# Projections of the last attention stage as three fp16 products instead of one fp32 product

### What is the reference?

```python
def _L1_conv_ref(inputs, Wq, bq, Wk, bk, Wv, bv, gamma):
    f = jnp.einsum('bhwc,cd->bhwd', inputs, Wq) + bq      # 128 -> 16
    g = jnp.einsum('bhwc,cd->bhwd', inputs, Wk) + bk      # 128 -> 16
    h = jnp.einsum('bhwc,cd->bhwd', inputs, Wv) + bv      # 128 -> 128
    ...
    s = jnp.einsum('bnd,bmd->bnm', f, g)
    beta = jax.nn.softmax(s, axis=-1)
    o = jnp.einsum('bnm,bmc->bnc', beta, h)
    return gamma * o.reshape(B, H, W, Cc) + inputs
```

### What was edited?

The weights of the three projections are loaded as one tensor, scaled by 16 and split into a high and a low fp16 part (ScalarE in step 1, GpSimd in step 2). ScalarE now writes the turned sum of each chunk as a high fp16 part; a new VectorE instruction per chunk, `low_of_x2`, reads PSUM again and writes the low part, after which PSUM is free. Each projection is three fp16 products added up in PSUM. The scale is undone in the exponential and in the values' scale; a further small VectorE instruction scales a bias.

```diff
@@ -85,9 +86,11 @@
         fc2_ws = sb("fc2_ws", [128, HBLK, DIM])
         fc2_w16 = sb("fc2_w16", [128, 2, SPLIT, DIM], F16)
         cols = sb("cols", [128, 2])
-        fg_w = sb("fg_w", [128, 128])
+        fgv_w = sb("fgv_w", [128, 2 * DIM])
+        fgv_ws = sb("fgv_ws", [128, 2 * DIM])
+        fgv_w16 = sb("fgv_w16", [128, 2, 2 * DIM], F16)
+        fg_bs = sb("fg_bs", [128, 1])
         fg_b = sb("fg_b", [128, 2])
-        wv = sb("wv", [128, DIM])
         bv = sb("bv", [128, 2, DIM])
         ln_const = sb("ln_const", [128, 3, TPC])
         mask_max = sb("mask_max", [128, 1])
...
@@ -313,6 +320,8 @@
                 if in_range(c, -2):
                     low_of_a(c + 2, u)
                 if c == FIRST_CHUNK - 1:
+                    pool.wait_ge(fgv_hi, 1)
+                    pool.tensor_tensor(fgv_w16[:, 1], fgv_ws[:], fgv_w16[:, 0], ALU.subtract).then_inc(fgv_lo, 1)
                     pads()
                 if c >= FIRST_CHUNK:
                     if c == FIRST_CHUNK:
...
@@ -430,6 +439,7 @@
 
                 if c == FIRST_CHUNK and slot in (0, 2):
                     h = slot // 2
+                    pe.wait_ge(fgv_lo, 1)
                     pe.wait_ge(x2_done, h + 1)
                     wait(pe, fg_ready, h)
                     project_fg(pe, 0, h)
...
@@ -582,6 +592,13 @@
                 dve.tensor_tensor(y_t[:, u, 1, :], ps[:, YT_BANK, :], y_t[:, u, 0, :], ALU.subtract)\
                     .then_inc(l2_ready, 1)
 
+            def low_of_x2(c):
+
+                dve.wait_ge(x2_hi, c + 1)
+                part = slice(c * CHUNK, c * CHUNK + CHUNK)
+                dve.scalar_tensor_tensor(out=x2_16[:, 1, part], in0=ps[:, OUT_BANK, :], scalar=cols[:, 0:1],
+                                         in1=x2_16[:, 0, part], op0=ALU.add, op1=ALU.subtract).then_inc(x2_done, 1)
+
             def first_maxima():
 
                 dve.wait_ge(half_max, 2 * BT)
...
@@ -632,6 +649,8 @@
                 first_batch(c, 0)
                 if in_range(c, 1):
                     hidden(c - 1, 1)
+                if in_range(c, 2) and c <= CHUNKS:
+                    low_of_x2(c - 2)
                 first_batch(c, 1)
                 if in_range(c, 1):
                     hidden(c - 1, 2)
...
@@ -702,14 +721,14 @@
             def turned_x2(c):
 
                 act.wait_ge(x2_turned, c + 1)
-                act.activation(x2_all[:, c * CHUNK:c * CHUNK + CHUNK], ps[:, OUT_BANK, :], ACT.Identity,
-                               bias=cols[:, 0:1]).then_inc(x2_done, 1)
+                act.activation(x2_16[:, 0, c * CHUNK:c * CHUNK + CHUNK], ps[:, OUT_BANK, :], ACT.Identity,
+                               bias=cols[:, 0:1]).then_inc(x2_hi, 1)
 
             def first_batch(c, slot):
 
                 if c == FIRST_CHUNK and slot in (0, 2):
                     if slot == 0:
-                        act.wait_ge(pads_set, PADS + 2)
+                        act.wait_ge(pads_set, PADS + 3)
                     high_rows(act, 0, slot // 2)
                 if c == CHUNKS:
                     if slot < 2:
...
@@ -742,6 +761,10 @@
                     high_of_a(c + 2, u)
                 if in_range(c, 0):
                     high_of_y(c, u)
+                if isinstance(c, int) and c == 1:
+                    act.activation(fgv_ws[:], fgv_w[:], ACT.Copy, scale=LSCALE).then_inc(fgv_scaled, 1)
+                    act.wait_ge(fgv_scaled, 1)
+                    act.activation(fgv_w16[:, 0], fgv_ws[:], ACT.Copy).then_inc(fgv_hi, 1)
 
             def early(left):
                 if left == 5:
...
@@ -1410,21 +1433,24 @@
         def v_bank(b, h):
             return (PRJ_BANK, YT_BANK)[h] if b == 0 else AUX
 
-        def tokens(b, first, count):
-            return x2_all[:, b * NB + first:b * NB + first + count]
+        TERMS = ((0, 0), (0, 1), (1, 0))
+
+        def tokens(part, b, first, count):
+            return x2_16[:, part, b * NB + first:b * NB + first + count]
 
         def project_fg(pe, b, h):
-            pe.matmul(ps[:, fg_bank(b, h), :], fg_w[:], tokens(b, 512 * h, 512), start=True, stop=True)\
-                .then_inc(fg_done, 1)
-
-        def four_tiles(pe, b, h, bank, right):
+            for n, (ws, xs) in enumerate(TERMS):
+                last = pe.matmul(ps[:, fg_bank(b, h), :], fgv_w16[:, ws, 0:DIM], tokens(xs, b, 512 * h, 512),
+                                 start=(n == 0), stop=(n == 2))
+            last.then_inc(fg_done, 1)
+
+        def project_v(pe, b, h):
             for k in range(4):
-                last = pe.matmul(ps[:, bank, 128 * k:128 * k + 128], tokens(b, 512 * h + 128 * k, 128), right,
-                                 start=(k == 0), stop=True, skip_group_check=True)
-            return last
-
-        def project_v(pe, b, h):
-            four_tiles(pe, b, h, v_bank(b, h), wv[:]).then_inc(v4_done, 1)
+                for n, (xs, ws) in enumerate(TERMS):
+                    last = pe.matmul(ps[:, v_bank(b, h), 128 * k:128 * k + 128],
+                                     tokens(xs, b, 512 * h + 128 * k, 128), fgv_w16[:, ws, DIM:2 * DIM],
+                                     start=(k == 0 and n == 0), stop=(n == 2), skip_group_check=True)
+            last.then_inc(v4_done, 1)
 
         def turn_maxima(pe, b, bank):
 
...
@@ -1439,7 +1465,8 @@
             dve.wait_ge(pads_set, PADS)
             dve.scalar_tensor_tensor(out=gbv[:], in0=bv[:, 0], scalar=cols[:, 1:2], in1=bv[:, 1], op0=ALU.mult,
                                      op1=ALU.add).then_inc(pads_set, 1)
-            dve.tensor_scalar(fg_bm[:], fg_b[:, 0:1], fg_b[:, 1:2], None, ALU.mult).then_inc(pads_set, 1)
+            dve.tensor_scalar(fg_bs[:], fg_b[:, 0:1], LSCALE, None, ALU.mult).then_inc(pads_set, 1)
+            dve.tensor_scalar(fg_bm[:], fg_b[:, 0:1], fg_b[:, 1:2], LSCALE, ALU.mult, ALU.mult).then_inc(pads_set, 1)
 
         def rows_of(dve, b, h):
 
...
@@ -1448,7 +1475,7 @@
             if b == 3:
                 dve.wait_ge(st4_done, BT)
             dve.scalar_tensor_tensor(out=xr[:, b % 3, 512 * h:512 * h + 512], in0=ps[:, fg_bank(b, h), :],
-                                     scalar=fg_b[:, 0:1], in1=fgh[:, count % 2, :], op0=ALU.add,
+                                     scalar=fg_bs[:], in1=fgh[:, count % 2, :], op0=ALU.add,
                                      op1=ALU.subtract).then_inc(fg_ready, 1)
 
         def low_values(dve, b, h):
...
@@ -1718,6 +1745,8 @@
                     maxima_turned(dve, b + 1, AUX)
                 for k in maxima_of_step(T)[:1]:
                     maximum(k)
+                if T == 0:
+                    mlp_dve(dve)[3](CHUNKS - 1)
                 if b < B:
                     if n in (2, 3) and b + 2 < B:
                         rows_of(dve, b + 2, n - 2)
...
@@ -1752,7 +1781,8 @@
                 b, n = T // BT, T % BT
                 act.wait_ge(st4_done, T + 1)
                 wait_low(act, T - E_BUFS)
-                act.activation(e4[:, T % E_BUFS, :], two(ST4), ACT.Exp).then_inc(exp4_done, 1)
+                act.activation(e4[:, T % E_BUFS, :], two(ST4), ACT.Exp, scale=1.0 / (LSCALE * LSCALE))\
+                    .then_inc(exp4_done, 1)
                 if T == 0:
                     mlp_act(act)[4](CHUNKS - 1)
                 if n == 1 and b >= 1:
```

More of the change, by code:

```diff
@@ L41 @@
 VSCALE = 16.0
+LSCALE = 16.0
 ROWS = 32
@@ L208, in build @@
         REST = ((fc1_w, "fc1_w"), (fc1_b, "fc1_b"), (fc2_w, "fc2_w"), (proj_b, "proj_b"),
-                (cols, "cols"), (fg_w, "fg_w"), (fg_b, "fg_b"), (wv, "wv"), (bv, "bv"))
+                (cols, "cols"), (fgv_w, "fgv_w"), (fg_b, "fg_b"), (bv, "bv"))
         REST_LOADS = 16 * len(REST)
@@ L234, in build @@
         x2_done = sem("x2_done")
+        x2_hi = sem("x2_hi")
+        fgv_scaled = sem("fgv_scaled")
+        fgv_hi = sem("fgv_hi")
+        fgv_lo = sem("fgv_lo")
         pads_set = sem("pads_set")
@@ L292, in shift @@
                 pool.wait_ge(x2_turned, c + 1)
-                pool.wait_ge(pads_set, PADS + 2)
+                pool.wait_ge(pads_set, PADS + 3)
                 rows = x_all[:, c * TPC:c * TPC + TPC]
@@ L671, in bias @@
                     .then_inc(fc1_b_ready, 1)
-            return body, early, bias
+            return body, early, bias, low_of_x2
         def mlp_act(act):
@@ L1336, in build @@
         until_mlp.close()
-        x2_all = sb("x2_all", [128, TOK])
+        x2_16 = sb("x2_16", [128, 2, TOK], F16)
         sg = sb("sg", [128, 2, CHUNK])
@@ L1458, in low_values @@
                                      in0=ps[:, v_bank(b, h), :].rearrange("p (n d) -> p n d", n=4),
-                                     scalar=VSCALE, in1=val[:, b % 2, 0, 4 * h:4 * h + 4, 0:DIM],
+                                     scalar=VSCALE / LSCALE, in1=val[:, b % 2, 0, 4 * h:4 * h + 4, 0:DIM],
                                      op0=ALU.mult, op1=ALU.subtract).then_inc(v4_ready, 1)
@@ L1482, in high_values @@
```

(9 more changed lines are left out.)

### Where does the old version spend its time?

One profiled execution on the slowest core, in us unless ns is written; L12 is line 12 of the kernel. 1 busy time (PEld: TensorE's weight loads), 2 busy tenths in 40 slices (PEclk: granted clock), 3 DMA queues, 4 the chain that ended last, 5 costly groups with the idle time before them and its releaser, 6 DMA issues.

```text
span 391.5 us, 12541 instructions
## 1 busy us (share of the span) xinstructions
PE 350.5 (90%) x4900; PEld 229.4 (59%) x4900; DVE 300.3 (77%) x818; ACT 273.9 (70%) x447; POOL 274.8 (70%) x326
## 2 busy tenths in 40 slices
PE   2668999899999999998979989999997999999993
PEld 0334665555666666665746655566555675767673
DVE  6758988788888888889785668787766778697433
ACT  2466988887877788887664365443567788878892
POOL 7476966677777677799565867766536687788842
PEclk9999999999999999999699999999999999999998
DMA  6701100111011011110000010000010102010012
GB/s 195 242 22 29 30 22 22 31 29 30 23 32 32 26 27 28 29 29 17 2 3 2 0 28 2 2 1 3 2 26 3 29 2 67 15 40 18 22 35 59
DMA packets 15596, 12.29 MB, mean 31 GB/s; under 512 B 3991, under 2 KB 14136, under 8 KB 15544
## 3 DMA queue, kind: packets, MB, share of 16 engines
q1 hardware_dynamic: 14208, 11.03, 9.8%
q10 hardware_dynamic: 1336, 0.54, 0.5%
HBM read 4.22 MB, written 2.10 MB: 16 GB/s over the span
## 4 chain that ended last, share of the span: by engine, by line
PE 60%; DVE 17%; ACT 5%; DMA 5%; issue 5%; SPq 3%; POOL 3%; POOLq 0%; ACTq 0%; DVEq 0%
PE ps L359 8%; PE ps L1580 7%; PE ps L911 6%; DMA k_t<-qk_t 5%; PE ps L939 5%; PE ps L993 4%; PE ps L932 4%; PE ps L901 3%; PE ps L920 3%; SPq L871 3%; PE ps L379 3%; PE ps L903 2%; DVE mx L1676 2%; PE ps L1422 2%; PE ps L375 2%
## 5 line engine op out<-in xcount | busy, mean ns | idle before, releaser
L1297 POOL TENSOR_TENSOR p_lo<-e_buf,p_hi 128x1024 f16<-128x1024 f32 x32 | 68.2, 2131 | 6.7 <-ACT p_hi L1153 4.7
L1787 POOL TENSOR_TENSOR el<-e,eh 128x1024 f16<-128x1024 f32 x28 | 59.6, 2132 | 17.6 <-ACT eh L1766 17.3
L1289 POOL TENSOR_TENSOR rot<-ta,tb 128x256 f32<-128x256 f32 x32 | 23.3, 728 | 38.0 <-DVE tb L1084 37.2
L359 PE MATMUL ps<-y_t,fc_w 128*128 128x512 f16 x192 | 46.2, 380 | 2.5 <-DVE hid L532 1.1
L1111 DVE TENSOR_REDUCE ps<-ps 128x16 f32<-128x1024 f32 x32 | 39.4, 1233 | 7.4 <-PE ps L920 6.5
L911 PE MATMUL ps<-mask,identb 128*128 128x512 bf16 x128 | 39.8, 393 | 6.0 <-DMA k_t<-qk_t 5.9
L1223 ACT ACTIVATE e_buf<-ps 128x1024 f32<-128x1024 f32 x32 | 32.7, 1023 | 14.5 <-PE ps L932 14.3
L288 POOL TENSOR_TENSOR hl<-hid,hh 128x512 f16<-128x512 f32 x24 | 27.6, 1157 | 19.7 <-DVE yn L569 10.6
L1580 PE MATMUL ps<-val,eh 128*128 128x129 f16 x512 | 36.5, 220 | 2.2 <-DVE ob L1710 1.6
L1580 PEld LDWEIGHTS ps<-val,eh 128*128 128x128 f16 x512 | 31.2, 98 | 12.0 <-issue 8.8
L1755 ACT ACTIVATE e<-ps 128x1024 f32<-128x1024 f32 x32 | 32.6, 1020 | 7.9 <-PE ps L1569 7.6
(11 more groups left out here) (166 smaller groups left out, 1005.4 us busy)
## 6 DMA issues: line engine op xcount, KB each, us to landing
k_t<-qk_t SPq DMA_DIRECT2D x126, 32.0 KB, 1.9
x_all<-in_x SPq DMA_DIRECT2D x8, 256.0 KB, 4.5
out<-ob SPq DMA_DIRECT2D x8, 192.0 KB, 2.1
yr<-xr SPq DMA_DIRECT2D x16, 64.0 KB, 2.0
mask_f<-in_mask SPq DMA_DIRECT2D x1, 512.0 KB, 3.8
fc_w<-in_fc_w SPq DMA_DIRECT2D x1, 512.0 KB, 5.9
out<-ob SPq DMA_DIRECT2D x4, 128.0 KB, 2.1
fc_w<-in_fc_w SPq DMA_DIRECT2D x1, 256.0 KB, 5.6
```

Source lines behind the costliest of these rows:

```text
L359: last = pe.matmul(ps[:, bank, :], fc1_w16[:, ws, 128 * block_:128 * block_ + 128], y_t[:, v, ys, :], start=(n == 0), stop=(n == 2))
L1297: pool.tensor_tensor(p_lo[:, u], e_buf[:, u], p_hi[:, u], ALU.subtract).then_inc(plo_done, 1)
L1787: pool.tensor_tensor(el[:, T % H_BUFS, :], e4[:, T % E_BUFS, :], eh[:, T % H_BUFS, :], ALU.subtract).then_inc(el_done, 1)
```

### What were the times without the change?

| | |
|---|---|
| median of 3 runs (lowest to highest) | 393.1 us (390.09 to 394.24) |
| profiled execution | 393.27 us, span 391.5 us |
| busy in the span: TensorE, VectorE, ScalarE, GpSimd | 350.5, 300.3, 273.9, 274.8 us |
| 260.2 to 272.9 us (one MLP step): TensorE, VectorE, ScalarE, GpSimd busy | 12.30, 10.11, 5.59, 8.61 us of 12.70 |
| 327.0 to 350.7 us (one image of the last stage): the same | 22.19, 19.19, 19.96, 18.59 us of 23.70 |
| mean of one: exponential `e` (L1755), its high part `eh` (L1766), `fgh` (L1474) | 1020, 1055, 780 ns |
| TensorE's granted clock, 210 to 370 us | 1.00 of full speed |

### Faster or slower?

Change in run time: +0.86%.

The changed kernel took 396.23 us (median of 20 runs, 393.8 to 398.38) against 393.39 us before (20 runs, 390.09 to 397.37): ratio 1.0086, 95% interval 1.0063 to 1.0109. It is slower, by some 0.9%. Medians and ranges are over all runs, ratios leave out slow ones (over 1.5% above the fastest of the same kernel), so that the two can differ by some tenths of a per cent. The profiled execution took 394.32 us, 1.9 us under the median, so its trace shows less of the loss than a usual execution has; its span is 392.5 us.

A forecast was written before the change was run, and what follows sets the result against it. TensorE was taken as the chain where the projections run. Gains of 5.5 us less costs of about 2.0 us gave net 3.5 us; with 0.5 us back to ScalarE, 393.1 - 3.0 = 390.1 us, range 387.3 to 393.3.

The forecast's parts named there:

- the eight at 1.3 us: VectorE's low parts, one per chunk: 0.9 us in MLP steps 4 to 7 plus 0.4 us entering the last stage.
- The projections' gain in the last stage: Four query-key projections from 1.05 to 0.68 us, six values projections from 1.09 to 0.67 us: 4.0 us gained.
- taken back by ScalarE: Last-stage tiles with a query-key projection: ScalarE's 2.86 us against TensorE's about 2.8 us, counted as 0.5 us lost.
- The last MLP step: Four projections there, already shorter before the change, should gain about 0.9 us.
- MLP steps 4 to 7: Low part precedes the second half-maximum; mostly absorbed by VectorE's idle 0.67 us, next half score waits: 0.9 us lost.
- The entry of the last stage: Row maxima are the chain and VectorE idles only 0.23 us, so the low part costs 0.4 us.
- Step 3: Two projections gain about 0.6 us; the weights' low part on GpSimd, with the extra bias instruction, costs 0.75 us.
- The forecast's strongest way to the slower side: All low parts on the chain, ScalarE bounding the last stage, 1.5 us gain left: 398 us; slower by over 1%: 0.08.

### Why was the prediction wrong?

390.1 us were predicted, 3 us faster; 396.2 us were measured, 2.8 us slower (1.7 us slower in a second comparison, 394.6 against 392.9).

The main cause is the low part that VectorE writes for each chunk; the forecast priced the eight at 1.3 us and gave the one in step 3 no price. With these eight instructions left out (zeros in their place, all projections kept; whether the zeros have an effect of their own was not tried), the kernel took 390.0 us, beside 392.6 before (four runs, ratio 0.9897, 0.9831 to 0.9964); the changed kernel took 394.6 and 396.2 us in its two comparisons (ratios 1.0050 and 1.0086). They cost in two ways. Directly, as instructions on the chain: 1.25 us in step 3, 1.13 us in steps 4 to 7 and 0.33 us at the entry of the last stage, 2.7 us. And through TensorE's clock: with products that nobody reads put into TensorE's wait in step 3 and around three row maxima at the entry of the last stage, and VectorE's work untouched, the changed kernel went from 394.6 to 392.8 us, level with before (ratio 0.9997, 0.9962 to 1.0032).

**The projections' gain in the last stage** was to be 4.0 us, with 0.5 us taken back by ScalarE. The mechanism was right, the size was off: 2.78 us came out (fourth row maximum to last output sum, 83.93 before, 81.15 with the clock held). Each projection became 0.30 to 0.31 us cheaper, not 0.37 and 0.42: the price of three fp16 products was read in the MLP steps, as 0.68 and 0.67 us (fc1's row there shows 0.71), and between the scores and the sum with the values they take 0.75 to 0.82 us. And the gain was counted for ten projections, but nine lie on the chain: at the start of the second image VectorE is the chain (from a row maximum through the output sums to `xr`), and the first query-key projection runs beside it. Two of the nine gained 0.30 us and seven 0.31: 2.77 us, the measured size. ScalarE took nothing back: a tile with a projection went from 3.17 to 2.86 us, the 0.31 us of the projection itself.

**The last MLP step** was to gain 0.9 us and gained 0.87. **MLP steps 4 to 7** were to lose 0.9 us and lost 1.13, 0.28 each: the low part ahead of the second half maximum makes the next half score wait, as forecast. **The entry of the last stage** was to lose 0.4 us and lost 0.33.

**Step 3 is the first step that failed.** It was counted as 0.6 us gained against 0.75 us on GpSimd and VectorE, in sum about +0.15; it lost 1.69 us. The sum asked what VectorE's low parts do to VectorE's own later work, and not who waits for them. The second query-key projection needs the low part of chunk 1, which stands in VectorE's program behind a hidden product, and TensorE's wait ahead of that projection grew from 1.35 to 3.54 us. With that one instruction moved ahead in VectorE's order, the step took 14.82 us instead of 16.07 and the kernel 393.1 us in the median. The other 0.44 us of the loss come from a smaller miss: only the second of the step's two projections lies on the chain, so that 0.29 us were gained and not 0.6, against 0.63 us on GpSimd and 0.07 us for the bias.

**The clock is the second, and was not in the sum at all.** The durations were taken from stretches at 1.00 and added up as if they would stay there. In one trace of the changed kernel the granted clock was 0.5, 1.2 GHz, for about 3.4 us behind the entry of the last stage, where TensorE had been busy for about half of each microsecond: 1.6 us lost. In the other it fell there and also behind step 3, during the wait of 3.54 us: 1.0 us more, and 2.2 us in a trace with the same step 3 and unread products at the entry alone. The fall is not sure in any one execution: in the kernel before it came at the entry in two traces of four. The Trainium skill, "TensorE: Matmul & The Clock Gate", section "Loop structure matters more than you think", says that the arrangement of the loops, by the waits that it leaves to TensorE, settles whether products run at the full clock. The traces agree in part: with the two waits filled the clock stayed at 1.00, but one and the same kernel, the one before, kept it at the entry in two traces and lost it in two. The Trainium skill, "TensorE: Matmul & The Clock Gate", section "What's actually happening", says that the number of slow products at a kernel's start varies between runs of one kernel; here the falls in the middle of the kernel vary in the same way.

**The end** is the third, and was not in the sum either: from the last output sum to the end of the span the traces of the kernel before take 3.7 to 3.9 us in three cases of four and 4.97 us in one, those of the changed kernel 4.9 and 5.2 us, and those of its variants 4.6 to 5.5 us, also with all low parts left out. The difference is the landing of the last store: without it 1.55 to 1.7 us are left in all eleven traces. Why the store lands later stays open.

Put together: -0.5 us on the chain at the full clock, about +1 us at the end, and falls of the clock, which from step 2 on cost 1.6 and 2.6 us in the two traces of the changed kernel, and 0, 0, 1.6 and 1.6 us in the four of the kernel before, 1.3 us more in the mean. That adds up to 1.8 us, the 1.7 us of the second comparison; of the 2.8 us of the first, about 1 us isn't placed by these few traces. At the full clock the change gains nothing either: of two traces that reach the end of step 2 alike (217.4 and 217.6 us) and have no fall from there to the last output sum, the one of the kernel before is of an execution of 390.65 us, the one of the changed kernel with its waits filled of 391.65 us. The forecast's strongest way to the slower side, low parts whole on the chain and ScalarE limiting the last stage, is not what happened: ScalarE didn't limit, and of the 5.9 us that eight low parts take on VectorE (0.74 us each) 2.7 us reached the chain. With the low parts left out the kernel gained 2.5 us in the median. What share of the executions loses the clock at each place stays open; eleven traces are too few for that.

### What carries over to other kernels?

Work that is moved to an engine with time to spare still has a place in that engine's order: look for the consumer of each new result, and for what stands ahead of it in the queue, before counting it as absorbed. Count a cheaper instruction only where it lies on the chain: one projection of ten here did not. Where TensorE bounds a kernel, each of its waits can have a second price, if the clock falls behind it, so read the granted clock behind the longest waits of the trace, and take more than one trace. Products whose result nobody reads, put into such a wait, show whether the clock is the cause: here 1.75 us came back.

### What did the runs show of the hardware that was not expected?

- Twelve unread products of 512 columns in a wait of 3.54 us and twelve more around three maxima cost nothing that shows in the step's time (16.04 us with them, 16.07 without at the full clock) and gave 1.75 us in the median.
- The clock at the entry of the last stage fell in all three traces that had the low part between the maxima and no unread products, in two of six without that low part, and in neither of the two with unread products. Behind step 3 it fell in two of four traces with a wait of about 3.5 us, in one of two with 2.27 us, and in none of four with 1.35 us.
- The last store of 128 KB (the kernel before, then the changed one; the last number is us from issue to landing) landed later in the first trace of the changed kernel:

```profile
out<-ob SPq DMA_DIRECT2D x1, 128.0 KB, 2.3
```

```profile
out<-ob SPq DMA_DIRECT2D x1, 128.0 KB, 3.3
```

In the other traces before it took 2.1, 3.3 and 2.1 us, in the six others with the changed weights and their tiles 3.0 to 3.9 us. Each of the three earlier stores of 128 KB took 2.1 us in all four traces before; in the seven others the first took 2.1 us in six and the third 2.9 to 3.9 us. The stores themselves are unchanged; tensors lie elsewhere in memory and there is one load less at the start. Whether it is one of these was not tried.
